# A recommendation tower with pairwise field products: tiles of 256, 512, 512, 512 and 256 rows in place of 256, 384, 512, 512 and 384, with the turns, crosses and weight loads re-timed

**Profiler page.** How to read it: one execution, slowest core, us unless ns; L and a number is a source line. 1 busy time by engine, 2 the same in 40 slices (tenths; PEclk the granted TensorE clock), 3 DMA queues, 4 the chain that set the end, 5 groups by cost and what they waited for, 6 DMA issues and landing times.

```text
span 825.3 us, 16504 instructions
## 1 busy us (share of the span) xinstructions
PE 784.6 (95%) x4864; PEld 329.3 (40%) x4864; DVE 619.4 (75%) x602; ACT 573.9 (70%) x4242; POOL 484.0 (59%) x518
## 2 busy tenths in 40 slices
PE   0579999999999999999999999999999999999998
PEld 0245564444444333333333333333333344434344
DVE  0358888878788888777679888777768898776771
ACT  0017995688778786977687786977667788766751
POOL 6777777777777777777773577774640377200000
PEclk9999999999999999999999999999999999999999
DMA  3561111111111111111110011110100011000000
GB/s 105 212 241 29 27 29 26 29 27 29 28 28 28 27 28 27 28 27 28 29 28 14 18 29 27 29 27 17 25 17 1 14 27 28 13 1 3 1 2 0
DMA packets 18543, 27.96 MB, mean 34 GB/s; under 512 B 9024, under 2 KB 9208, under 8 KB 17816
## 3 DMA queue, kind: packets, MB, share of 16 engines
q0 software_dynamic: 16384, 16.81, 10.4%
q1 hardware_dynamic: 1352, 8.53, 2.7%
q10 hardware_dynamic: 720, 1.58, 0.6%
HBM read 26.87 MB, written 0.01 MB: 33 GB/s over the span
## 4 chain that ended last, share of the span: by engine, by line
PE 71%; POOL 18%; issue 7%; DVE 2%; DMA 1%; DVEq 0%; ACT 0%; POOLq 0%
PE proj L690 30%; POOL rows L431 18%; PE z_ps L719 16%; PE proj L707 11%; PE desk_ps L732 5%; PE proj L669 3%; PE desk_ps L753 2%; PE proj L694 2%; PE proj L732 1%; DMA rows<-tbl,ids_sb 1%; DVE prod_x L616 1%; PE proj L753 1%; DVE prod L587 0%; DVE prod L593 0%; PE desk_ps L727 0%
## 5 line engine op out<-in xcount | busy, mean ns | idle before, releaser
L431 POOL DMA_INDIRECT rows<-tbl,ids_sb x512 | 483.3, 944 | 224.5 <-issue 153.8
L507 ACT ACTIVATE prod_x<-prod_x 128x64 f32<-128x64 f32 x2048 | 490.0, 242 | 63.3 <-DVE prod_x L616 62.7
L603 DVE TENSOR_TENSOR prod<-proj,vT 128x768 f32<-128x768 f32 (+2 forms) x356 | 371.0, 1078 | 82.2 <-PE proj L690 81.1
L507 ACT ACTIVATION_READ_ACCUMULATOR prod_x<-prod_x 128x1 f32 x2048 | 385.4, 188 | 0.0
L690 PE MATMUL proj<-vT,w_sb 64*128 64x384 f32 (+2 forms) x1760 | 369.6, 531 | 2.6 <-DVE vT L570 1.1
L690 PEld LDWEIGHTS proj<-vT,w_sb 64*128 64x128 f32 x1760 | 157.0, 189 | 194.2 <-issue 75.9
L616 DVE TENSOR_TENSOR prod_x<-proj,rows 128x1024 f32<-128x1024 f32 x128 | 155.8, 1217 | 39.2 <-PE proj L707 37.1
L719 PE MATMUL z_ps<-prod,sel 128*32 128x384 f32 (+2 forms) x1840 | 179.5, 513 | 0.0
L707 PE MATMUL proj<-w_sb,vT 64*128 64x512 f32 x512 | 137.1, 612 | 1.3 <-DVE prod L587 0.6
L494 ACT ACTIVATE v_lone<-vT 64x384 f32<-64x384 f32 (+2 forms) x80 | 43.4, 543 | 77.5 <-DVE vT L570 76.6
L719 PEld LDWEIGHTS z_ps<-prod,sel 128*32 128x32 f32 x1840 | 49.3, 109 | 115.0 <-issue 81.8
(11 more groups left out here) (34 smaller groups left out, 122.3 us busy)
## 6 DMA issues: line engine op xcount, KB each, us to landing
rows<-tbl,ids_sb POOLq DMA_INDIRECT x512, 2.4
w_sb<-w_cols SPq DMA_DIRECT2D x1, 2944.0 KB, 18.5
w_sb<-w_cols SPq DMA_DIRECT2D x1, 1920.0 KB, 11.4
w_sb<-w_cols SPq DMA_DIRECT2D x1, 1408.0 KB, 6.4
w_sb<-w_cols SPq DMA_DIRECT2D x1, 1024.0 KB, 5.0
w_sb<-w ACTq DMA_DIRECT2D x1, 1024.0 KB
w_sb<-w ACTq DMA_DIRECT2D x1, 512.0 KB
w_sb<-w_cols SPq DMA_DIRECT2D x1, 384.0 KB, 3.2
```

The lines of the kernel that those rows point to most:

```text
L431: pool.indirect_dma_start(rows[:, turn % GROUP_RING, blk, at:at + EMBED], None, tables[field], bass.IndirectOffsetOnAxis(ap=ids_sb[:, FIRS ...
L507: last = act.activation(x, x, ACT.Copy, accum_out=z_x[:, t % 2, blk, at + p:at + p + 1])
L603: last = dve.tensor_tensor(into[:, :, at], slot[:, :, at], target, ALU.mult)
```

**Starting point.**

| | before |
|---|---|
| median of 3 runs | 827.09 us (827.02 to 827.16) |
| the profiled execution's own time | 827.11 us |
| its span in the profile | 825.3 us |
| TensorE (PE) busy | 784.6 us, 95% |
| VectorE (DVE) busy | 619.4 us, 75% |
| ScalarE (ACT) busy | 573.9 us, 70% |
| GpSimd (POOL) busy | 484.0 us, 59% |

**Reference program.**

```python
# 2048 rows, 32 fields, 64 numbers each; all float32
e = stack([tbl_f[ids[:, f]] for f in range(32)], axis=1)    # 2048 x 32 x 64, rows gathered by id
p, q = e[:, ids_x, :], e[:, ids_y, :]                       # the 496 pairs of fields (i, j), i < j
z = einsum('bpj,bpj->bp', einsum('bpi,pij->bpj', p, w), q)  # w: 496 x 64 x 64
h = concatenate([z, dense_ctx], axis=1)                     # 2048 x (496 + 16)
h = maximum(h @ W_top1 + b_top1, 0.0)                       # 512 x 512
h = maximum(h @ W_top2 + b_top2, 0.0)                       # 512 x 256
y = h @ W_top3                                              # 256 x 1
```

**Change tried.** Tile 1 grows from three blocks of 128 rows to four, and the last tile shrinks from three to two, so it packs two columns. In tile 1 twins from index 4 on are each turned alone, at the latest place that lies three units ahead of their first use (before: pairs from index 4 on at such places); in a tile of two blocks after the first, the later half is turned in pairs at such places. In tile 1 the crosses start at twin 9 instead of twin 10, and every fourth one is summed by one VectorE instruction instead of 16 of ScalarE. Columns between the lowest four twins and the others are ordered so that twins 3 and 2 come first, then 1 and 0. In tile 0 a twin is turned two units ahead only from index 11 on (before 6). The weights come in pieces of 6, 8, 8, ... slots, one after each turned twin (before 6, 16, 22, 30 and 46 slots, the last three one after the other); the ids of tiles 1 to 4 are loaded behind the fifth piece instead of behind the last. The tower's parameters are loaded at the second copy of z of tile 0, not after the turn of twin index 8.

```diff
-TILE_BLOCKS = [2, 3, 4, 4, 3]
+TILE_BLOCKS = [2, 4, 4, 4, 2]
@@ column_units
-    across = [("twin", a, m) for m in range(TWINS - 1, GROUP - 1, -1) for a in low if keep(a, m)]
+    high = range(TWINS - 1, GROUP - 1, -1)
+    across = [("twin", a, m) for a in low[:2] for m in high if keep(a, m)]
+    across += [("twin", a, m) for m in high for a in low[2:] if keep(a, m)]
@@ tile_units
-    start = {g: first(GROUP * g) if t == 0 else first(GROUP * max(CROSS) + 2) if t == 1 else 1 for g in CROSS}
+    start = {g: first(GROUP * g) if t == 0 else first(GROUP * max(CROSS) + 1) if t == 1 else 1 for g in CROSS}
@@
-W_CUTS = [0, 6, 22, 44, 74, W_SLOTS]
+W_CUTS = [0] + list(range(6, W_SLOTS - 4, 8)) + [W_SLOTS]
@@
+def by_vector(n):
+    t = max(t for t in range(TILES) if CROSS0[t] <= n)
+    return t in VECTOR_SUMS and (n - CROSS0[t]) % VECTOR_SUMS[t] == VECTOR_SUMS[t] - 1
+
+VECTOR_SUMS = {1: 4}
-AHEAD, AHEAD_FROM = 2, 6
+AHEAD, AHEAD_FROM = 2, 11
+
+def turn_groups(t):
+    by = 2 * PACK[t]
+    if t == 1:
+        return ([((k, k + 1), False) for k in range(0, GROUP, 2)] +
+                [((k,), True) for k in range(GROUP, TWINS)])
+    if PACK[t] > 1:
+        return ([(tuple(range(k, k + by)), False) for k in range(0, TWINS // 2, by)] +
+                [((k, k + 1), True) for k in range(TWINS // 2, TWINS, 2)])
+    return [(tuple(range(k, k + by)), False) for k in range(0, TWINS, by)]
@@ schedule
-        by = 2 * PACK[t]
-        for k in range(TWINS - by, -1, -by):
-            ks = tuple(range(k, k + by))
-            first = min(u for u, x in enumerate(UNITS[t]) if turned_for(t, x) > k)
-            spots, lead = (ends, LEAD) if t > 1 or k < GROUP else (anywhere, SHORT_LEAD)
+        for ks, late in reversed(turn_groups(t)):
+            first = min(u for u, x in enumerate(UNITS[t]) if turned_for(t, x) > ks[0])
+            spots, lead = ([(t, u) for u in range(len(UNITS[t]))], SHORT_LEAD) if late else (ends, LEAD)
...
-            while cross and place(*cross[0]) + SUM_LAG <= place(t, u):
-                out.append(("S", *cross.pop(0)))
+            for c in list(cross):
+                if place(*c) + (1 if by_vector(nth(*c)) else SUM_LAG) <= place(t, u):
+                    out.append(("S", *c))
+                    cross.remove(c)
@@ sync
-            sp.wait_ge(s_turn, turn_count(0, 1))
-            load_weights(1)
-            sp.wait_ge(s_turn, turn_count(0, 4))
-            for g in range(2, len(W_CUTS) - 1):
+            for g in range(1, len(W_CUTS) - 1):
+                sp.wait_ge(s_turn, turn_count(0, g + 1))
                 load_weights(g)
-            sp.dma_start(ids_sb[:, first:, :], ids[:, first:, :]).then_inc(s_ids[1], 16)
+                if g == 4:
+                    sp.dma_start(ids_sb[:, first:, :], ids[:, first:, :]).then_inc(s_ids[1], 16)
@@ scalar
-                if (kind, t, n) == ("T", 0, (8,)):
+                if (kind, t, n) == ("Z", 0, 1):
                     load_parameters()
-                elif kind == "S":
+                elif kind == "S" and not by_vector(nth(t, n)):
                     sum_cross(t, n)
@@ vector
+                if t:
+                    dve.wait_ge(s_prod, max(last_use(t - 1, TWINS - 1 - k) for k in ks) + 1)
...
+            def sum_cross(t, u):
+                _, s, g, blk = UNITS[t][u]
+                dve.wait_ge(s_prod, UNIT0[t] + u + 1)
+                wait(dve, s_flip, t - 1)
+                at = CROSSES.index((s, g)) * PER_CROSS
+                dve.tensor_reduce(z_x[:, t % 2, blk, at:at + PER_CROSS],
+                                  prod_x[:, nth(t, u) % CROSS_RING, :].rearrange("p (n c) -> p n c", c=EMBED),
+                                  AX.X, ALU.add).then_inc(s_sum[1], 1)
```

More of the change, by code:

```diff
@@ L212, in schedule @@
     ends = [(t, unit_of_pack(t, n)) for t, n in visits]
-    anywhere = [(1, u) for u in range(len(UNITS[1]))]
     turns = {}
@@ L216, in schedule @@
         limit = ends[-1]
-        by = 2 * PACK[t]
-        for k in range(TWINS - by, -1, -by):
-            ks = tuple(range(k, k + by))
-            first = min(u for u, x in enumerate(UNITS[t]) if turned_for(t, x) > k)
-            spots, lead = (ends, LEAD) if t > 1 or k < GROUP else (anywhere, SHORT_LEAD)
+        for ks, late in reversed(turn_groups(t)):
+            first = min(u for u, x in enumerate(UNITS[t]) if turned_for(t, x) > ks[0])
+            spots, lead = ([(t, u) for u in range(len(UNITS[t]))], SHORT_LEAD) if late else (ends, LEAD)
             spot = max(s for s in spots if place(*s) <= place(t, first) - lead and s < limit and s not in turns)
             for m in (TWINS - 1 - k for k in ks):
-                assert place(*spot) >= last_use(t - 1, m), (t, k, spot, last_use(t - 1, m), UNIT0[t])
+                assert place(*spot) >= last_use(t - 1, m), (t, ks, spot, last_use(t - 1, m), UNIT0[t])
             turns[spot] = ("T", t, ks)
@@ L345, in tower_kernel @@
         s_red = sem("reduced")
-        s_sum = sem("cross_summed")
+        s_sum = [sem("cross_summed_by_scalar"), sem("cross_summed_by_vector")]
         s_flip = sem("cross_sums_turned")
@@ L397, in group_slot, with summed @@
             return (t * GROUPS + GROUPS - 1 - g) % GROUP_RING
+        def summed(n):
+            mine = by_vector(n)
+            return s_sum[mine], sum(by_vector(x) == mine for x in range(n + 1))
         def group_turn(t, k):
@@ L507, in sum_cross @@
                     last = act.activation(x, x, ACT.Copy, accum_out=z_x[:, t % 2, blk, at + p:at + p + 1])
-                last.then_inc(s_sum, 1)
+                last.then_inc(s_sum[0], 1)
             def flip(t):
@@ L541, in _ @@
             for kind, t, n in EVENTS:
-                if (kind, t, n) == ("T", 0, (8,)):
+                if (kind, t, n) == ("Z", 0, 1):
                     load_parameters()
-                elif kind == "L":
+                if kind == "L":
                     copy_lone(t, n)
-                elif kind == "S":
+                elif kind == "S" and not by_vector(nth(t, n)):
                     sum_cross(t, n)
@@ L613, in multiply_cross @@
                 dve.wait_ge(s_proj, U + 1)
-                wait(dve, s_sum, n - CROSS_RING + 1)
+                if n >= CROSS_RING:
+                    dve.wait_ge(*summed(n - CROSS_RING))
                 target = rows[:, group_slot(t, g), blk:blk + 1, :].to_broadcast([P, 2, GROUP_COLS])
@@ L637, in _ @@
                     turned(t, n)
+                elif kind == "S" and by_vector(nth(t, n)):
+                    sum_cross(t, n)
                 elif kind == "U" and UNITS[t][n][0] == "cross":
@@ L724, in flip @@
             def flip(t):
-                pe.wait_ge(s_sum, CROSS0[t + 1])
+                for mine in (False, True):
+                    sums = [n for n in range(CROSS0[t], CROSS0[t + 1]) if by_vector(n) == mine]
+                    if sums:
+                        pe.wait_ge(*summed(sums[-1]))
                 for blk in range(TILE_BLOCKS[t]):
```

**After the run.** The edit cost 1.2% of the run time.

The changed kernel took 836.66 us (median of 4 runs, 836.16 to 836.96) against 827.07 us for the kernel before on the same chip: ratio 1.0115, 95% interval 1.0103 to 1.0127. It is 9.6 us slower. The profiled span grew by 9.7 us, from 825.3 to 835.0.

What follows compares the result with a forecast made beforehand. TensorE was taken to bound the kernel once the gathers caught up. Terms of -6 + 1.5 - 1 us made about -5.5, so 821.5 us was expected, between 816.5 and 826.5; faster 0.80, same 0.08, slower 0.12.

Steps and rivals of the forecast that it cites:

- TensorE's work would stay the same: Whole kernel: 704 projections of 384 columns cost 139.8 us, their replacements 140.5, sums over products give that back; 0 net.
- the start would gain about 6 us: Start of the kernel: weights in pieces let rows land sooner, taking an estimated 6 us out of the 9.3 us wait.
- the reading: From 40 to 60 us: gathers queue behind three weight loads in one burst, which largely makes the 9.3 us wait.
- Carrying those 6 us to the end: Start to end of kernel: the 6 us gained early counted in full in the sum of about -5.5 us.
- a twin of tile 1 would land every 9.4 us: Tile 1: four blocks need 128 gathers, about 150 us at 17 in 20 us; a twin every 9.4 us, not 7.1.
- The 1 to 2 us of new waits: Tile 1: TensorE, some 6 us earlier, meets the eighth or ninth twin before it has landed; 1 to 2 us lost.
- The prediction's own counter-case: Tile 1: twins 9 to 5 land late, five waits of 2 to 3 us, about 831 us; slower given 0.12.
- the VectorE sums lie off the path: Tile 1: the sums moved to VectorE do not affect the end; no term in the sum.

Runs made afterwards that it cites:

- the first four runs: Changed kernel with sizes alone put back (832.01 us), start alone put back (841.36), identity transposes added (838.33); kernel before with weight pieces alone (827.60).

**Why the prediction was wrong.**

It said 821.5 us, 5.5 us faster; the kernel became 9.6 us slower. The main cause is the rate of the gathers against a larger second tile. GpSimd issues one gather of 128 rows each 1.25 us, without a pause from the start into tile 2. With four blocks in tile 1 the seventh twin (a pair of fields, gathered together) is whole after 120 gathers, and TensorE transposed it at 154.03 us; with three blocks the eighth is whole after 112, at 144.05. TensorE had no other work ahead of that turn (the transposes of a twin) in its list, stood idle 4.1 us (1.9 us at an earlier turn), and ran at half clock until about 161 us. With the first twin's eight gathers of that tile taken off GpSimd (plain copies of fixed rows in their place), and nothing else changed, the kernel took 827.89 us, 0.3 us over the kernel before instead of 9.6.

Point by point:

- That TensorE's work would stay the same was right: 784.6 us busy before and 790.8 after, but 783.2 with the eight gathers fewer, where TensorE does the same work. The 7.6 us between the last two are in the main time at a lower clock.
- That the start would gain about 6 us was right at first: TensorE came to the seventh turn of tile 0 at 39.85 us instead of 44.64, and by 60 us it had idled 26.9 us instead of 33.7. It was put down to the wrong wait. The longest wait, 9.3 us, is the one for the very first rows, ahead of the large weight loads, and is 9.2 us after; what shrank are the waits ahead of 38.8 and 44.6 us, from 5.5 and 5.2 us to 0.8 and 0.7. There the reading holds: before, a gather issued at 41.7 us, while the weights were moving, landed 8.0 us later, where gathers otherwise take about 2.4.
- Carrying those 6 us to the end is the step that turned the sign. Two things took them. First, the new start spends its own lead: with only the old tile sizes put back TensorE waited for no rows behind 60 us, and yet it began tile 1 at 132.38 us, like the kernel before (132.31); the weights in pieces alone began it at 128.7. So the rest of what the change does ahead of tile 1 (later turns in tile 0, the order of the low columns, the tower's parameters later) costs these 3.6 us; which part does was not run. In the changed kernel TensorE waited 4.6 us from 60 to 122 us, 4.0 of them for VectorE, instead of 1.6. Second, a lead that lasts is not on the path, as the gathers are: the weights in pieces alone, in the kernel before, brought tile 1 forward by 3.6 us, TensorE then waited 4.0 us for rows that it turned at 144.15 us as ever, and the time was 827.60 us against 827.27. Seeing TensorE busy from 60 us on, I took it for the bound; the chain of waits before had 18% of the span on GpSimd's gathers, and I did not ask until when.
- That a twin of tile 1 would land every 9.4 us was mis-sized. It came from 17 gathers counted in each 20 us; the starts of neighbouring gathers are 1.25 us apart (148.94 and 150.19), so it is 10.0 us per twin, and over 120 gathers the error is about 9 us. The 1 to 2 us of new waits were 6.0 us. The prediction's own counter-case, TensorE waiting for twins of tile 1 and ending at 831 us, was the right mechanism, given too small a chance and price.
- That the clock might fall was left out. In the 4.1 us of idleness ahead of 154 us, TensorE's granted clock went from 1.00 to 0.50 and stayed there to 160 us: 3.71 us for 8 projections that take 1.92 at full clock, 1.09 for a turn that takes 0.66, and 2.57 for 16 sums that take 1.85, together 2.9 us. So this wait of 4.1 us went with about 7 us lost. This is the low one of its two levels, 1.2 of 2.4 GHz. The Trainium skill, page "TensorE: Matmul & The Clock Gate", section "Part 1: The HAM clock gate", says that the throttled state is the default and that activity lifts it; the clock row of this trace agrees in direction. That the idleness brought the fall is read from the traces, not isolated: with eight gathers fewer, wait and fall went together.
- That the VectorE sums lie off the path was wrong. With the crosses of tile 1 (projections of one twin onto eight fields) summed by ScalarE again, and the rest of the change kept, the kernel took 833.62 us, 6.0 us over the kernel before instead of 9.6; TensorE's waits for VectorE from 160 to 340 us fell from 3.6 to 0.7 us. VectorE is busy 155.2 of those 180 us, and 149.7 without the sums; as I read it, a sum in its queue lets the next projection's slot come free later.

With only the old tile sizes put back, the kernel took 832.0 us, 4.7 us over the kernel before. All of that lies in tile 1, which took 148.1 us instead of 143.2: the VectorE sums and the single turns (1.1 us) are in it; how the rest divides was not run. In tile 1 the new order of the low columns pays: with the old start put back as a whole it took 841.4 us, for the sixteenth twin of tile 1 was then needed before it landed at 243.9 us. The 9.3 and 3.6 us that the two runs took off add up to 3.3 us more than 9.6; if they add, the rest of the change gains about that much, but no run has both.

**What to carry to other kernels.**

Judge a gain at the start by when a later piece of work begins, not by busy or idle time of the stretch: later stalls can eat it, and so can a producer. When a producer runs without a pause and the consumer only just keeps up, compute for each turn of the consumer how many pieces must have landed, times the time of one piece read between two neighbouring starts; an earlier consumer then earns a wait, not time. A larger tile belongs where the producer is well ahead. Price a wait of some us of TensorE with the slower stretch behind it, and an engine "off the path" by how full it is in that stretch, not over the whole span.

**What the runs showed of the hardware.**

- Falls of the clock also followed shorter gaps. After, the granted clock was 0.61 and 0.53 in the two stretches of 2 us from 54 us, behind a wait of 1.8 us for VectorE that ended at 53.7 us, and 0.50 and 0.65 from 92 us, behind three turns in a row that each waited about 0.7 us or less. A wait of 2.7 us for rows at 154 us, in the run with the sums put back, was followed by 0.50 from 156 to 158 us.
- The granted clock can stand at 1.00 while TensorE runs slower. In both kernels 16 projections of 256 columns take 3.8 us at 25.5 us, with the column at 1.00, and 2.0 us where they run at full clock. The timeline of TensorE after:

```profile
25.51 3.79 PE L733 MATMUL proj<-vT,w_sb 64*128 64x256 f32 x16 [0.56 <-DVE vT L600]
...
132.31 2.00 PE L733 MATMUL proj<-vT,w_sb 64*128 64x256 f32 x16
```

- So a column at 1.00 does not show that the clock was kept. In the kernel before it is 1.00 behind the waits of 5.5 and 5.2 us that end at 38.8 and 44.6 us; in the run with the start put back it is 0.50 behind waits of 6.2 and 4.9 us at the same turns. The 16 projections behind them are slow in both. First the kernel before, then that run:

```profile
45.23 3.55 PE L690 MATMUL proj<-vT,w_sb 64*128 64x256 f32 x16
44.53 3.25 PE L733 MATMUL proj<-vT,w_sb 64*128 64x256 f32 x16
```

  The mean of the column misleads likewise: in 15 executions of the kernel before beside the first four runs it is 0.987 in some and 1.000 in others, with times from 827.07 to 827.38 us.

- A gather's bar of 0.94 us on GpSimd is not its landing, which came 2.5 us after the issue. The Trainium skill, page "Perfetto Trace Analysis", section "DMA Instruction — SWDGE (GPSIMD)", says that this window ends when the descriptors are made and not when the data has moved; the trace agrees, with the next gather starting 1.25 us after the last while the rows are still under way.
